# Expert tiles in the order of the strip pairs, with each pair's combination placed between the tiles

## The chip, the cores and the metric

The kernel runs on one core of a Trainium2 chip. The metric is the device time of one execution in microseconds. The engines are TensorE (PE; PEld is its weight load), VectorE (DVE), ScalarE (ACT), GpSimd (POOL) and SyncE (SP). SP, ACT and POOL issue DMAs; 16 DMA engines carry them out.

## The reference

One block of a network on x of 8 images, 128 channels, 56 x 56 pixels, fp32: neighbourhood attention with a residual, then a mixture of experts with a residual.

```python
x = x + _L0_conv_ref(_ln_c(x), ...)              # 7x7 neighbourhood attention, 16 heads
t = _to_tokens(x)                                # (8, 3136, 128)
t = t + _L0_ffn_ref(_ln_t(t), ...)
# _L0_ffn_ref: 8 experts, hidden width 512, the two best per token
topk_p, topk_i = jax.lax.top_k(softmax(x_flat @ W_router), 2);  topk_p /= topk_p.sum(-1)
for e in range(8):
    y = relu(x_flat @ W1[e] + b1[e]) @ W2[e] + b2[e]
    out = out + combine[:, e:e + 1] * y          # combine is zero where e was not chosen
```

There are 25088 tokens, so 50176 rows of expert work.

## The kernel before

**First block: attention and routing.** The image is worked off in 56 pairs of strips of 4 rows, 448 pixels (tokens) each. Behind the attention of a pair its 448 tokens are routed: top two experts, shares, and the place of each row in the expert's own region of `xrows` in DRAM (region e starts at e x CAP). `cap` carries the next free place of each expert from pair to pair, in two buffers. GpSimd scatters the rows (bf16 high and low halves, share, destination) by indirect DMA. When the last pair is through, `tables` (L850 and after) makes on one partition, on VectorE, the tables of the tiles: `e_tab`, the expert of each of NT = 105 tiles of T = 512 rows, and `b_tab`, the row of `xrows` at which it begins. The tiles go expert by expert; an expert's last tile is filled up with null rows, and tiles beyond the last expert's are null tiles (DUMMY = 7 places). `splits` (L876 and after) then makes the low halves of the weights, two VectorE operations of 128 x 4096. A barrier ends the block.

**Second block: the experts, then the combination.** `moe_tiles` runs a body over the 105 tiles on each engine: 8 tiles written out, a hardware loop (`Fori`) of 8 tiles a trip with the tile number in a register, and the last tile written out. The helper `early(i, n)` drops waits of the first tiles.

- SP, per tile: reads `b_tab`, waits until tile i-4 has had its first product, issues the transposing load `xT` (L1228), the `meta` load (shares and destinations, L1231, after the scatters of tile i-8), and through `bring_x1` a chunk of x1 (the residual) every second tile, so that all 56 chunks of 448 tokens lie in SBUF at the end.
- TensorE, step i: `first(i)`, 12 matmuls of 512 columns (L1280) into banks 0 to 3, then `second(i-1)`, 48 of 128 (L1294) into bank 4 or 5.
- ScalarE: relu of tile i, 7 operations (L1404). VectorE, step i: `hidden(i)`, four subtractions and a cast for the low halves (L1329, L1331), then `gated(i-1)`, bias and share (L1336, L1342), which writes `ye`; it waits for the scatters of tile i-5.
- GpSimd: `spread(i)`, four indirect DMAs that scatter the 512 rows of `ye` to `yrows` (L1386). A token's two results have a place each in `yrows`.

After the last tile `out_tiles` runs over CT = 56 chunks. SP waits for all scatters, then fetches two row blocks of 224 KB per chunk, up to 8 chunks ahead (`fetch`, L1260). VectorE adds the two (`add_rows`, L1360), TensorE transposes the sum in four pieces (`turn_out`, L1314, banks 6 and 7), VectorE adds x1 (`add_x1`, L1369), ScalarE issues the store of 224 KB (`store`, L1413). `oo` and `ys` have two buffers each.

Every engine runs its instructions in the order written; semaphores alone tie the engines together. Nothing plans the order.

Of the kernel before, what the change touches and what calls it, by code (L numbers as in the profile page):

```python
# [63 lines left out]
ZR = 8  # L64
# [7 lines left out]
for name_, width_ in (("strict", HALF), ("order", E), ("caps", E), ("dest", 2 * QT), ("ndest", 4 * (E + DUMMY)), ("thr", NTHR),  # L72
                      ("tri", (E + 1) * E), ("iota", NT)):
    TAB[name_] = TABW
    TABW += width_
# [6 lines left out]
WIN_DMAS = 16 * (KW + 2)  # L82
AVW = 66


def build(nc, x, qkv_w_t, rpb, proj_w_t, proj_b, w_router, w1, b1, w2, b2, cst, win, cst2, out):
# [9 lines left out]
    with ExitStack() as ctx:  # L96
# [29 lines left out]
        cap = sb("cap", [HALF, 2, E])  # L126
# [17 lines left out]
        def asb(name, shape, dt=FP32):  # L144
# [88 lines left out]
            r_gap r_gapr r_eg r_share r_gate r_pos r_prod r_idxf r_idx r_cap r_xn r_hi r_lo r_dest r_both r_sc0 r_sc1 w2_in split_h split1 split2 t_ready null_done null_in""".split()  # L233
        s = {n: sem(n) for n in names}

        with nc.Block() as block:
# [196 lines left out]
            def _(pe):  # L433
# [136 lines left out]
                def r_positions(Q, par):  # L570
# [6 lines left out]
                              cap[:, par].unsqueeze(1).to_broadcast([HALF, QT + 1, E]), start=True, stop=False)  # L577
# [39 lines left out]
                for Q in (PAIRS - 2, PAIRS - 1):  # L617
                    for m in sorted(R_STEPS):
                        R_STEPS[m](Q, Q % 2)


            @block.vector
            def _(v):
# [136 lines left out]
                def places(c, par):  # L760
# [3 lines left out]
                    v.tensor_copy(cap[:, 1 - par], bank[6][0:HALF, STRIP + QT * E:STRIP + (QT + 1) * E]).then_inc(s["r_cap"], 1)  # L764
# [75 lines left out]
                spare = near[0:1].rearrange("p a b c k -> p (a b c k)")  # L840
                ind, inds = (spare[:, k * NT * E:(k + 1) * NT * E].rearrange("p (n e) -> p n e", e=E) for k in range(2))
                rest = spare[:, 2 * NT * E:]
                more = rest[:, 0:E * NTHR].rearrange("p (e n) -> p e n", e=E)
                rest = rest[:, E * NTHR:]
                cumw = rest[:, 0:(E + 1) * E].rearrange("p (a b) -> p a b", b=E)
                rest = rest[:, (E + 1) * E:]
                cnt, ntile, step, cum = rest[:, 0:E], rest[:, E:2 * E], rest[:, 2 * E:3 * E], rest[:, 3 * E:4 * E + 1]
                ef, bf = rest[:, 4 * E + 1:4 * E + 1 + NT], rest[:, 4 * E + 1 + NT:4 * E + 1 + 2 * NT]

                def tables():  # L850
                    v.wait_ge(s["r_cap"], PAIRS + 1)
                    v.tensor_copy(n_tab[:], cap[0:1, 0]).then_inc(s["t_ready"], 1)
                    v.tensor_tensor(cnt, cap[0:1, 0], tcol("caps", E, 1), ALU.subtract)
                    v.drain()
                    v.tensor_tensor(more, cnt.unsqueeze(2).to_broadcast([1, E, NTHR]),
                                    tcol("thr", NTHR, 1).unsqueeze(1).to_broadcast([1, E, NTHR]), ALU.is_gt)
                    v.drain()
                    v.tensor_reduce(ntile, more, AX.X, ALU.add)
                    v.drain()
                    v.tensor_tensor(cumw, tcol("tri", (E + 1) * E, 1).rearrange("p (a b) -> p a b", b=E),  # L860
                                    ntile.unsqueeze(1).to_broadcast([1, E + 1, E]), ALU.mult)
                    v.tensor_scalar(step, ntile, -float(T), float(CAP), ALU.mult, ALU.add)
                    v.drain()
                    v.tensor_reduce(cum, cumw, AX.X, ALU.add)
                    v.drain()
                    v.tensor_tensor(ind, tcol("iota", NT, 1).unsqueeze(2).to_broadcast([1, NT, E]),
                                    cum[:, 1:E + 1].unsqueeze(1).to_broadcast([1, NT, E]), ALU.is_ge)
                    v.drain()
                    v.tensor_tensor(inds, ind, step.unsqueeze(1).to_broadcast([1, NT, E]), ALU.mult)
                    v.tensor_reduce(ef, ind, AX.X, ALU.add)  # L870
                    v.drain()
                    v.tensor_reduce(bf, inds, AX.X, ALU.add)
                    v.tensor_scalar(e_tab[:], ef, float(E - 1), None, ALU.min).then_inc(s["t_ready"], 1)
                    v.drain()
                    v.scalar_tensor_tensor(out=b_tab[:], in0=tcol("iota", NT, 1), scalar=float(T), in1=bf,
                                           op0=ALU.mult, op1=ALU.add).then_inc(s["t_ready"], 1)  # L876
# [299 lines left out]
        y0, y1 = (work[0:HALF, k].rearrange("p (r n c) -> p r n c", r=ZR, c=C) for k in range(2))  # L1176
        ys = sb("ys", [HALF, 2, QT, C])
        assert CT == 4 * (NT // MR - 1) + MR
        xo = sb("xo", [C, 3 * (NT // MR - 1) * TOK])
        more_x = held[:, 2 * E * FF:2 * E * FF + (NT // MR - 1) * TOK]  # L1180
        homes = ((xo[:], 3 * (NT // MR - 1)), (more_x, NT // MR - 1), (stage1[:], MR))

        def x1_chunk(c):
            for home, room in homes:
                if c < room:
                    return home[:, c * TOK:(c + 1) * TOK]
                c -= room
# [5 lines left out]
            z_home z_x0 z_x1 z_x2 z_x3 z_x4 z_x5 z_x6 z_x7 z_sum z_t z_out z_store0 z_store1""".split()  # L1193
# [3 lines left out]
        with nc.Block() as block:  # L1197
            RT = CT

            def moe_tiles(eng, body):  # L1200
                for i in range(MR):
                    body(i, i)
                with eng.Fori(MR, NT - MR, MR) as i:
                    for r in range(MR):
                        body(i + r, r)
                body(NT - 1, 0)
            assert NT % MR == 1

            def out_tiles(eng, body):
                for c in range(CT):  # L1210
                    body(c, c % ZR)
            assert CT % ZR == 0

            @block.sync
            def _(sp):
# [8 lines left out]
                def moe(i, r):  # L1224
# [8 lines left out]
                    bring_x1(i, r)  # L1233

                def bring_x1(i, r):
                    trips = NT // MR - 1
                    if isinstance(i, int):
                        if i < MR:
                            sp.dma_start(stage1[:, i * TOK:(i + 1) * TOK], x1[:, (4 * trips + i) * TOK:(4 * trips + i + 1) * TOK])\
                                .then_inc(s["z_home"], 16)  # L1240
                        return
                    trip = (i - r) * (TOK // MR) - TOK
                    if r in (1, 3, 5):
                        at_ = trip * 3 + (r // 2) * TOK
                        sp.dma_start(xo[:, bass.ds(at_, TOK)], x1[:, bass.ds(at_, TOK)]).then_inc(s["z_home"], 16)
                    elif r == 7:
                        sp.dma_start(more_x[:, bass.ds(trip, TOK)], x1[:, bass.ds(trip + 3 * trips * TOK, TOK)])\
                            .then_inc(s["z_home"], 16)
                moe_tiles(sp, moe)
# [69 lines left out]
            def _(v):  # L1319
# [42 lines left out]
                def add_x1(c, r):  # L1362
                    par = r % 2
                    v.wait_ge(s["z_t"], c + 1)
                    if c == 0:
                        v.wait_ge(s["z_home"], 16 * CT)
# [118 lines left out]
```

## Time and profile before

| | us |
|---|---|
| median of 3 runs | 2881.06 (2874.89 to 2892.05) |
| profiled execution | 2888.97 |
| its span | 2887.1 |
| PE busy | 2611.9 (90%) |
| DVE busy | 2207.1 (76%) |
| ACT busy | 2095.4 (73%) |
| POOL busy | 1583.7 (55%) |

The span is from the first to the last record. Busy time is a sum over instructions; matmuls are pipelined, so a busy TensorE is not one at its peak. The granted clock is the part of TensorE's full speed (2.4 GHz) that was granted: 1.00 is full, 0.50 half. In a timeline one row can stand for several like instructions (xN), from the first's start to the last's end, and the bracket tells how long the engine was idle before and what released it.

### The profile page before, as it was taken

How to read it: one execution, taken by the hardware profiler on the slowest of the kernel's cores; microseconds unless marked ns; L12 is line 12 of the kernel's file. 1: busy time of each engine (PE TensorE's matmuls, PEld its weight loads, DVE VectorE, ACT ScalarE, POOL GpSimd, SP SyncE). 2: the span in 40 equal slices, each digit the busy share in tenths (PEclk: the TensorE clock that was granted, in tenths of full speed). 3: DMA queues.
4: the chain of work that ended last, by engine and by line, in shares of the span. 5: the costliest groups of instructions: out<-in, count | busy, mean ns of one | idle time of the engine just before them, and what ended most of it. 6: DMA issues, size and time to landing. Idle time of an engine off the chain costs nothing. (4 is left out here: it accounts for less than half of the span.)

```text
span 2887.1 us, 100193 instructions
## 1 busy us (share of the span) xinstructions
PE 2611.9 (90%) x31450; PEld 2177.2 (75%) x31451; DVE 2207.1 (76%) x11775; ACT 2095.4 (73%) x5724; POOL 1583.7 (55%) x2025
## 2 busy tenths in 40 slices
PE   3789999999999999999999999999939999999733
PEld 2578888888888888888888888888826666677522
DVE  2458888888888888888888888888758888888656
ACT  0358888888888888888888888888837777777500
POOL 2025555555555555555555555556657777777700
PEclk9689999999999999999999999999969999999955
DMA  2476665666666566666656656666475445445398
GB/s 46 105 138 127 130 133 128 134 131 133 132 134 132 130 131 130 130 131 134 132 128 128 129 128 129 133 130 128 108 134 124 116 117 118 114 118 114 91 277 243
DMA packets 713929, 377.36 MB, mean 131 GB/s; under 512 B 422528, under 2 KB 669984, under 8 KB 713504
## 3 DMA queue, kind: packets, MB, share of 16 engines
q1 hardware_dynamic: 660704, 235.97, 44.0%
q10 hardware_dynamic: 24192, 81.67, 8.6%
q0 software_dynamic: 28608, 54.48, 6.3%
q8 instruction: 214, 3.51, 0.6%
q14 instruction: 211, 1.73, 0.2%
HBM read 233.43 MB, written 98.11 MB: 115 GB/s over the span
## 5 line engine op out<-in xcount | busy, mean ns | idle before, releaser
L1060 ACT ACTIVATE pr<-sc,nmx 128x100 f32<-128x100 f32 x3136 | 921.6, 370 | 49.7 <-DVE nmx L681 49.0
L961 POOL TENSOR_TENSOR oml<-om 128x256 f16<-128x256 f32 x784 | 479.9, 612 | 768.2 <-DVE om L709 759.5
L536 PE MATMUL bank<-vwin,pt 100*128 100x65 f32 x6272 | 802.3, 271 | 6.5 <-issue 6.2
L536 PEld LDWEIGHTS bank<-vwin,pt 100*128 100x128 f32 x6272 | 770.5, 194 | 11.6 <-issue 6.8
L681 DVE CUSTOM_DVE_ANT_0 sc<-bank,near 128x100 f32<-128x100 f32 x3136 | 633.6, 257 | 182.9 <-PE bank L513 165.1
L1068 ACT ACTIVATE pt<-bank 100x512 f32<-100x512 f32 x784 | 460.8, 588 | 177.1 <-PE bank L522 168.1
L1404 ACT ACTIVATE work<-bank,b_sb 128x512 f32<-128x512 f32 (+1 forms) x735 | 436.7, 700 | 167.5 <-PE bank L1280 165.7
L1386 POOL DMA_INDIRECT yrows<-ye,meta x420 | 449.7, 1071 | 154.6 <-issue 109.8
L522 PE MATMUL bank<-cst_sb,pr 128*100 128x128 f32 x3136 | 509.9, 286 | 0.0
L929 POOL DMA_INDIRECT xrows<-rows,idx x448 | 433.9, 969 | 114.8 <-issue 74.5
L513 PE MATMUL bank<-kimg,held 64*128 64x100 bf16 (+1 forms) x9408 | 382.6, 214 | 56.8 <-DVE nmx L681 53.6
L513 PEld LDWEIGHTS bank<-kimg,held 64*128 64x128 bf16 (+1 forms) x9408 | 254.0, 95 | 170.0 <-issue 78.1
L1331 DVE TENSOR_TENSOR work<-work 128x512 bf16<-128x512 f32 x420 | 290.2, 691 | 103.4 <-ACT work L1404 93.8
L522 PEld LDWEIGHTS bank<-cst_sb,pr 128*100 128x100 f32 x3136 | 312.3, 129 | 75.3 <-ACT pr L1060 0.3
L709 DVE TENSOR_TENSOR om<-bank,orec 128x256 f32<-128x256 f32 x784 | 332.4, 424 | 26.7
L1280 PE MATMUL bank<-xT,held 128*128 128x512 bf16 x1260 | 291.3, 381 | 49.6 <-DMA xT<-xrows 41.8
L1294 PEld LDWEIGHTS bank<-held,work 128*128 128x128 bf16 x5040 | 290.1, 98 | 24.9 <-issue 0.5
L1294 PE MATMUL bank<-held,work 128*128 x5040 | 298.4, 219 | 0.0
L681 DVE DVE_READ_ACCUMULATOR2_ANT nmx<- 128x1 f32 x3136 | 259.4, 83 | 1.4
L1280 PEld LDWEIGHTS bank<-xT,held 128*128 x1260 | 115.2, 98 | 190.7 <-issue 65.8
L699 DVE TENSOR_TENSOR orec<-bank,rec 128x32 f32<-128x32 f32 x784 | 150.1, 191 | 27.2
L1314 PE MATMUL bank<-cst_sb,ys 112*128 112x112 f32 x224 | 56.5, 407 | 102.7 <-DVE ys L1360 102.7
(132 smaller groups left out, 2990.8 us busy)
## 6 DMA issues: line engine op xcount, KB each, us to landing
vwin<-v_pix SPq DMA_DIRECT2D x1120, 60.5 KB
near<-bias_rows ACTq DMA_DIRECT2D x112, 600.0 KB, 4.8
work<-yrows SPq DMA_DIRECT2D x112, 224.0 KB, 3.9
held<-qring SPq DMA_DIRECT2D x896, 14.0 KB
v_pix<-vrow SPq DMA_DIRECT2D x56, 225.8 KB
xin<-in_x SPq DMA_DIRECT2D x56, 224.0 KB
xres<-in_x SPq DMA_DIRECT2D x112, 112.0 KB
x<-xres SPq DMA_DIRECT2D x112, 112.0 KB
```

Source lines behind the costliest of these rows:

```text
L513: mm = pe.matmul(ps_s[blk][:, t, :], q_, kh_[rows_], start=n == 0, stop=n == 2)
L522: mm = pe.transpose(ps_t[m % 2][0:NKEY, k * 128:(k + 1) * 128], pr[:, ring(m, par), k, :], ident)
L536: mm = pe.matmul(bank[4 + m % 2][:, at:at + 65], pt[:, m % 2, 2 * t + blk, :], vwin[:, st, 2 * u + t, 64 * blk:64 * blk + 65], start=True, ...
L681: i = v.tensor_tensor_reduce(out=sc[:, ring(m, par), k, :], in0=ps_s[k % 2][:, k // 2, :], in1=near[:, st, ct, k, :], scale=-1.0, scalar=- ...
L929: g.indirect_dma_start(out=xrows, out_offset=bass.IndirectOffsetOnAxis(ap=idx[:, par, j, n:n + 1], axis=0), in_=rowsi[:, par, j, n, :], in ...
L961: g.tensor_tensor(oml[:, st, u], om[:, st, u], om_h[:, st, u], ALU.subtract).then_inc(s["oml_done"], 1)
L1060: i = a.activation(pr[:, r, k, :], sc[:, r, k, :], ACT.Exp, bias=nmx[:, r, k:k + 1], scale=-1.0)
L1068: i = a.activation(pt[:, m % 2].rearrange("p a q -> p (a q)"), ps_t[m % 2][0:NKEY, :], ACT.Copy)
L1280: mm = pe.matmul(ps_h[f][:, :], a_[:, w], xT[:, r % XR, part, :], start=n == 0, stop=n == 2)
L1294: mm = pe.matmul(o[:, g * C:(g + 1) * C], a_[:, slot, tok], b_[:, w], start=f == 0 and g == 0 and n == 0, stop=f == FC - 1 and g == 3 and ...
L1386: g.indirect_dma_start(out=yrows, out_offset=bass.IndirectOffsetOnAxis(ap=meta[:, r, q, 1:2].bitcast(U32), axis=0), in_=ye[:, r % XR, q, : ...
L1404: j = a.activation(h[:, slot], ps_h[f][:, :], ACT.Relu, bias=b1_sb[:, bass.ds(e * FC + f, 1)])
```

## The change

The tiles are ordered by the pair in which they begin to fill: `cap` now keeps the free places after every pair, and `tables` computes on 112 partitions, one for each tile, how many tiles every expert has begun after each pair, which pair and expert tile `row` belongs to, and its place. Two transposes on TensorE turn the result into one row. Since a pair adds 896 rows, and eight experts may each have one tile begun but not full, `tiles_started(c)` bounds the tiles begun by pair c, whatever the routing was. `steps` writes out all 105 tiles and AHEAD + 4 = 11 steps more on every engine, and puts chunk c's part of the combination into step `tiles_started(c)` + AHEAD + late, AHEAD being 7. The hardware loop is gone, the store is no longer after all tiles, and x1 is fetched with the two row blocks, four chunks ahead.

```diff
-ZR = 8
+ZR = 4
+def tiles_started(c):
+    return min((2 * TOK * (c + 1) + E * (T - 1)) // T, NT)
+AHEAD = 7
-        cap = sb("cap", [HALF, 2, E])
+        cap = sb("cap", [HALF, B * NPAIR + 1, E])
-                    v.tensor_copy(cap[:, 1 - par], bank[6][0:HALF, STRIP + QT * E:STRIP + (QT + 1) * E]).then_inc(s["r_cap"], 1)
+                    v.tensor_copy(cap[:, c + 1], bank[6][0:HALF, STRIP + QT * E:STRIP + (QT + 1) * E]).then_inc(s["r_cap"], 1)
 # tables(), on VectorE: 31 operations with 15 drains, of which these show the manner
+                    v.tensor_tensor(begun, cap[:], tcol("caps", E, HALF).unsqueeze(1).to_broadcast([HALF, PAIRS + 1, E]), ALU.subtract)
+                    v.tensor_reduce(total, begun, AX.X, ALU.add)
+                    v.tensor_scalar(reached_, total, row, None, ALU.is_le)
...
+                    v.tensor_tensor(res[:, 1:2], oldsum, beyond, ALU.add).then_inc(s["t_rows"], 1)
+                    v.wait_ge(s["t_turned"], 1)
+                    v.tensor_copy(e_tab[:], ps_a[0:1, 0:NT]).then_inc(s["t_ready"], 1)
+                    v.tensor_copy(b_tab[:], ps_a[0:1, 128:128 + NT]).then_inc(s["t_ready"], 1)
 # second block
-            def moe_tiles(eng, body):
-                for i in range(MR):
-                    body(i, i)
-                with eng.Fori(MR, NT - MR, MR) as i:
-                    for r in range(MR):
-                        body(i + r, r)
-                body(NT - 1, 0)
+            def steps(body, *finish):
+                for i in range(NT + AHEAD + 4):
+                    if i < NT:
+                        body(i, i % MR)
+                    for step, late in finish:
+                        for c in range(CT):
+                            if tiles_started(c) + AHEAD + late == i:
+                                step(c, c % ZR)
 # SP
-                    bring_x1(i, r)
+                def fetch(c, r):
+                    n = tiles_started(c)
+                    for k in range(XR):
+                        sp.wait_ge(s[f"m_sc{k}"], 16 * 4 * ((n - k + XR - 1) // XR))
+                    if not early(c, ZR):
+                        sp.wait_ge(s["z_out"], c - ZR + 1)
+                    for j in range(2):
+                        src = bass.AP(yrows.tensor, c * (TOK * C) + j * (NTOK * C), [[QT * C, HALF], [1, QT * C]])
+                        sp.dma_start(y01[:, r, j].rearrange("p n c -> p (n c)"), src).then_inc(s[f"z_x{r}"], 16)
+                    sp.dma_start(xo[:, r], x1[:, c * TOK:(c + 1) * TOK]).then_inc(s[f"z_x{r}"], 16)
+                steps(moe, (fetch, 0))
 # TensorE, VectorE, GpSimd, ScalarE
-                out_tiles(pe, turn_out)
+                steps(tile, (turn_out, 1))
-                out_tiles(v, combine)
-                add_x1(CT - 1, ZR - 1)
+                steps(tile, (add_rows, 0), (add_x1, 2))
-                moe_tiles(g, spread)
+                steps(spread)
-                out_tiles(a, store)
+                steps(moe, (store, 3))
```

## Rows read from the trace of the kernel before

**Rows 1.** Windows: stretch, length, busy time (instructions) by engine, granted clock, DMA share, GB/s.
```profile
core 0: us, PE busy (x) PEld busy (x) DVE busy (x) ACT busy (x) POOL busy (x), PEclk, DMA share, GB/s
...
144.00:180.00 36.00, 29.80 (x327) 25.78 (x326) 20.35 (x131) 20.00 (x60) 8.32 (x13) 0.89 0.87 164
...
2160.00:2187.00 27.00, 26.79 (x307) 19.43 (x304) 23.05 (x37) 20.87 (x36) 20.89 (x21) 1.00 0.67 142
2231.00:2710.00 479.00, 472.10 (x5215) 335.03 (x5213) 384.12 (x609) 361.50 (x609) 373.00 (x348) 1.00 0.49 116
...
2741.00:2887.00 146.00, 56.48 (x224) 37.07 (x224) 85.93 (x112) 0.00 (x0) 0.00 (x0) 0.50 0.86 260
```

**Rows 2.** Timeline of TensorE, tiles: start, length, engine, line, operation, count, idle before.
```profile
2145.22 6.90 PE L1280 MATMUL bank<-xT,held 128*128 128x512 bf16 x24 [41.83 <-DMA xT<-xrows]
...
2154.91 2.75 PE L1280 MATMUL bank<-xT,held 128*128 128x512 bf16 x12
...
2181.35 2.76 PE L1280 MATMUL bank<-xT,held 128*128 128x512 bf16 x12
...
2716.04 2.76 PE L1280 MATMUL bank<-xT,held 128*128 128x512 bf16 x12
```

**Rows 3.** Timeline of TensorE in the attention, four transposes and what follows.
```profile
2073.34 0.64 PE L522 MATMUL bank<-cst_sb,pr 128*100 128x128 f32 x4
2073.82 0.37 PE L536 MATMUL bank<-vwin,pt 100*128 100x65 f32 x2
```

**Rows 4.** Timeline of the combination, its first fetches and its last chunks.
```profile
2737.78 8.31 SPq L1260 DMA_DIRECT2D work<-yrows  x17
2741.14 0.69 DVE L1360 TENSOR_TENSOR ys<-work 112x512 f32<-112x512 f32 x1 [15.29 <-DMA work<-yrows]
...
2880.03 0.68 DVE L1360 TENSOR_TENSOR ys<-work 112x512 f32<-112x512 f32 x1
2880.68 0.97 DVE L1369 TENSOR_TENSOR oo<-bank,stage 128x448 f32<-128x448 f32 x1
...
2881.58 0.68 DVE L1360 TENSOR_TENSOR ys<-work 112x512 f32<-112x512 f32 x1
...
2882.30 1.01 PE L1314 MATMUL bank<-cst_sb,ys 112*128 112x112 f32 x4 [0.53 <-DVE ys L1360]
2883.68 0.94 DVE L1369 TENSOR_TENSOR oo<-bank,stage 128x448 f32<-128x448 f32 x1 [0.55 <-DMA out<-oo]
```

**Rows 5.** Timeline of VectorE in the written-out tiles, from one ye to the next.
```profile
2178.14 0.69 DVE L1342 TENSOR_TENSOR ye<-bank,meta 128x512 f32<-128x512 f32 x1
...
2180.65 0.69 DVE L1331 TENSOR_TENSOR work<-work 128x512 bf16<-128x512 f32 x1 [0.47 <-issue]
...
2183.30 0.69 DVE L1342 TENSOR_TENSOR ye<-bank,meta 128x512 f32<-128x512 f32 x1
```

**Rows 6.** Timelines of VectorE and GpSimd between the blocks.
```profile
2109.25 0.15 DVE L852 CAST n_tab<-cap 1x8 int32<-1x8 f32 x1
...
2117.65 4.41 DVE L879 TENSOR_TENSOR held<-stage,held 128x4096 bf16<-128x4096 f32 x1
...
2117.66 9.54 POOL L929 DMA_INDIRECT xrows<-rows,idx  x1 [0.30 <-issue]
...
2131.22 0.93 POOL L929 DMA_INDIRECT xrows<-rows,idx  x1 [0.30 <-issue]
```

**Rows 7.** Groups by line of the loop, then timeline of scatters in one tile.
```profile
L1386 POOL DMA_INDIRECT yrows<-ye,meta x380 | 407.9, 1073 | 115.9 <-issue 100.0 <-DVE ye L1342 15.9
...
2304.18 0.96 POOL L1386 DMA_INDIRECT yrows<-ye,meta  x1 [0.31 <-issue]
...
2305.34 0.68 DVE L1331 TENSOR_TENSOR work<-work 128x512 bf16<-128x512 f32 x1
2305.45 1.41 POOL L1386 DMA_INDIRECT yrows<-ye,meta  x1 [0.30 <-issue]
```

More of the change, by code:

```diff
@@ L71 @@
 TABW = 0
-for name_, width_ in (("strict", HALF), ("order", E), ("caps", E), ("dest", 2 * QT), ("ndest", 4 * (E + DUMMY)), ("thr", NTHR),
-                      ("tri", (E + 1) * E), ("iota", NT)):
+for name_, width_ in (("strict", HALF), ("order", E), ("caps", E), ("dest", 2 * QT), ("ndest", 4 * (E + DUMMY)),
+                      ("tri", E * E), ("row", 1)):
     TAB[name_] = TABW
@@ L838, in _ @@
                             work(Q, Q % 2)
[L840 to L846, printed above, removed]
@@ L847, in _, with room @@
-                cnt, ntile, step, cum = rest[:, 0:E], rest[:, E:2 * E], rest[:, 2 * E:3 * E], rest[:, 3 * E:4 * E + 1]
-                ef, bf = rest[:, 4 * E + 1:4 * E + 1 + NT], rest[:, 4 * E + 1 + NT:4 * E + 1 + 2 * NT]
+                spare = near[0:HALF].rearrange("p a b c k -> p (a b c k)")
+                at_ = 0
+                def room(*shape):
+                    nonlocal at_
+                    n = int(np.prod(shape))
+                    part = spare[:, at_:at_ + n]
+                    at_ += n
+                    return part.rearrange("p (a b) -> p a b", b=shape[1]) if len(shape) == 2 else part
@@ L850, in tables @@
+                begun, fresh, part_ = room(PAIRS + 1, E), room(PAIRS, E), room(PAIRS, E)
+                total, reached_, now = room(PAIRS + 1), room(PAIRS + 1), room(PAIRS)
+                new, old, rank_, sel, place, squares = room(E), room(E), room(E), room(E), room(E), room(E, E)
+                oldsum, nth, beyond = room(1), room(1), room(1)
+                res = room(2)
+                row = tcol("row", 1, HALF)
                 def tables():
                     v.wait_ge(s["r_cap"], PAIRS + 1)
-                    v.tensor_copy(n_tab[:], cap[0:1, 0]).then_inc(s["t_ready"], 1)
@@ new lines, in tables @@
+                    v.drain()
+                    v.tensor_reduce(rank_, squares, AX.X, ALU.add)
+                    v.tensor_tensor(nth, row, oldsum, ALU.subtract)
+                    v.scalar_tensor_tensor(out=place, in0=tcol("order", E, HALF), scalar=float(CAP), in1=place,
+                                           op0=ALU.mult, op1=ALU.add)
+                    v.drain()
+                    v.tensor_scalar(sel, rank_, nth, None, ALU.is_equal)
+                    v.drain()
+                    v.tensor_tensor(sel, sel, new, ALU.mult)
@@ L1174, in build @@
         ye = sb("ye", [128, XR, 4, C])
-        y0, y1 = (work[0:HALF, k].rearrange("p (r n c) -> p r n c", r=ZR, c=C) for k in range(2))
+        y01 = sb("y01", [HALF, ZR, 2, QT, C])
         ys = sb("ys", [HALF, 2, QT, C])
[L1178 to L1187, printed above, removed]
+        xo = sb("xo", [C, ZR, TOK])
         oo = sb("oo", [C, 2, TOK])
@@ L1315, in turn_out, with tile @@
                     mm.then_inc(s["z_t"], 1)
-                out_tiles(pe, turn_out)
+                def tile(i, r):
+                    moe(i, r)
+                    if i == NT - 1:
+                        last = pe.value_load(e_tab[0:1, NT - 1:NT], min_val=0, max_val=E - 1)
+                        second(NT - 1, r, last)
+                steps(tile, (turn_out, 1))
             @block.vector
@@ L1405, in moe @@
                         j.then_inc(s["m_hf"], 1)
-                moe_tiles(a, moe)
                 def store(c, r):
```

110 lines of the change are left out of this document (45 added, 65 removed).

## The prediction

> **What bounds the kernel now.** I read the windows by stage first, then the timeline of each engine inside a stage, then the groups by line. The windows show three stages behind the attention: the expert tiles, a gap, the combination. In the tiles TensorE is busy 472.10 of 479 us at a granted clock of 1.00, VectorE 384.12, ScalarE 361.50, GpSimd 373.00, and the DMA engines have half their time free (0.49). In the combination TensorE's clock is 0.50, ScalarE and GpSimd compute nothing, and the DMA share is 0.86 [rows 1]: 38.5 MB (two row blocks of 224 KB in, one of 224 KB out, 56 times) pass while nothing else happens. So the last stage is bound by transfers, the one before by TensorE, and each leaves free what the other needs.
>
> The order of the tiles I follow by the starts of the first product (L1280). S0 is 2145.22, S2 (tile 2) 2154.91, S7 2181.35, S104, the last tile, 2716.04 [rows 2]. S2 to S104 are 102 steps in 561.1 us, 5.50 us each. Tiles 2 to 7 come from the eight tiles written out in front of the loop, with fixed addresses and fixed semaphore counts: five steps in 26.44 us, 5.29 each. From S104 to the end of the span at 2887.1 are 171.1 us.
>
> **The change part by part.** The fixed bound n(c) = min((896(c+1) + 4088) // 512, 105) gives n(0) = 9, n(49) = 95, n(50) = 97, n(55) = 105. SP's fetch of chunk c stands at step n+7, VectorE's sum of rows there too, TensorE's turn at n+8, VectorE's last sum at n+9, ScalarE's store at n+10. The first chunk begins at step 16, and turns of 50 chunks (c = 0 to 49) stand at steps up to 103, so before S104 or inside its predecessor; six remain.
>
> *The loop goes, every step is written out.* TensorE's step falls from 5.50 to the 5.29 of the written-out tiles [rows 2]: 102 x 5.29 = 539.6 us. If the loop was not what made the difference it stays at 5.50.
>
> *The turn on TensorE.* Four fp32 transposes per chunk go between second products. At the full clock the nearest row is the attention's four transposes of 128 columns, whose successor starts 0.48 us after them [rows 3]; in the combination the same turn of 112 columns spans 1.01 us at half clock [rows 4]. Bounds 0.42 (0.48 by columns) and 1.01; I take 0.48, since the clock in the tiles is 1.00. 50 x 0.48 = 24.0 us, all on the path: TensorE has no idle time to put it in.
>
> *The sums on VectorE.* The row sum starts 0.65 us before the last sum, and that 0.90 before the next row sum [rows 4]: 1.55 per chunk, 0.89 per step at 1.75 steps per chunk. A written-out step takes VectorE 5.16 us from ye to ye, of which 0.47 is waiting [rows 5]: 4.69 of its own. 4.69 + 0.89 = 5.58. TensorE's new step is 5.29 + 0.48 / 1.75 = 5.56. That is no cover to spare: they stand level. The delay is not direct, since a second product uses what VectorE made a step earlier, but jitter will not be absorbed any more. I add 0.08 us to each of the 89 steps from 16 on, 7 us (bounds 0, if VectorE only fills its waits, and 0.3 a step, if the two take turns: 27).
>
> *SP, ScalarE, GpSimd queues.* SP loses the x1 loads and gains three DMA issues per chunk, with waits; what stands behind them is the next tile's transposing load. The fetch at step n+7 wants the scatters of tile n-1 landed. The last tile began at 2716.04 and its scatters had landed when the first fetch left at 2737.78, 21.7 us later [rows 2, 4]; SP gets to that fetch when tile n+3 has had its first product, four steps and some 2.8 us after tile n-1 began, 24.8 us. 3 us to spare, and behind it the loads run three tiles ahead: nothing. The store is one issue on ScalarE; SP's issue of a plain load of the same size, the nearest there is, is bounded above by 8.31 / 17 = 0.49 us [rows 4], and ScalarE is busy 361.50 of 479 us, 4.15 of a step of 5.50 [rows 1]: nothing. DMA: 0.86 x 146 = 126 us of engine time spread over 500 us adds 0.25 to 0.49; in the written-out tiles, with an x1 load in each, the share was already 0.67 and TensorE was busy 26.79 of 27 us [rows 1]. Hidden.
>
> *The tables.* Between 2109.25 and 2117.65 VectorE makes the tables in 8.4 us, then two weight splits take 4.41 each; a GpSimd scatter that began with them lasted 9.54 us, and GpSimd ended at 2132.15 [rows 6]. The new tables have 31 VectorE operations for 13, most of them shorter, and a trip through TensorE: between 8.4 and, by their number, 20 us; I take 13. The splits move back by 4 to 5 us, but in that time GpSimd gets three more scatters done ahead of the block, and so finishes about when it did. I take +1 us (bounds -5 and +4).
>
> *The tail.* Behind S104 the last fetch is again bound by the last scatter: 21.7 us [rows 2, 4]. Landing 3.4 (2737.78 to 2741.14), row sum to turn 0.72, turn to last sum at best 1.1, and from the start of the last sum to the end 3.4 (2883.68 to 2887.1): 30.3, with some slack of 0.1, 30.4 for 171.1 [rows 4]. The earlier five chunks go in the shadow of the last scatters. Bounds 25 (GpSimd without its backlog) and 42.
>
> **The sum.** Switch +1.0; S2 to S104 539.6 + 24.0 + 7.0 = 570.6 for 561.1, +9.5; tail 30.4 for 171.1, -140.7. Together -130.2: the span goes from 2887.1 to 2756.9, the execution from 2888.97 to 2758.8. That execution was 7.9 us over the median of the runs, 2881.06; with the same difference the median becomes 2751.
>
> **The rivals.**
>
> *GpSimd becomes the bound.* A scatter takes 0.96 us, with 0.30 before it, but 1.41 when it starts 0.11 us after a VectorE subtraction of two SBUF tiles; the one beside both splits took 9.54 [rows 6, 7]. On the mean of the loop a scatter and its gap are 1.073 + 0.305, 5.51 us for four: already level with the step. The row sum is one more operation with two SBUF inputs, 0.68 us long. If two scatters per tile meet such an operation instead of one, GpSimd needs 4 x 1.26 + 2 x 0.44 = 5.93 per tile against the 5.59 which my sum leaves it (from 2160 to the last landing less 1.3, over 105): 105 x 0.34 = 36 us more, 2787. For it: the operation is there and VectorE's gaps close up. Against: one hit per tile is what 105 tiles show, and a longer step gives more room. Chance 0.27.
> The Trainium skill ("SBUF — State Buffer", section "Who interferes with whom") says that a Vector instruction with two SBUF inputs and a GpSimd instruction that reads SBUF exclude each other for the whole instruction, while one with a single SBUF input does not. By that rule the row sum joins the blockers and the last sum, which reads PSUM and one SBUF tile, does not; the 1.41 and 9.54 us rows agree with it [rows 6, 7].
>
> *The loop was not the cause of 5.50.* Then the step stays and 102 x 0.21 = 21 us return, less the jitter term, which would be covered: about 2768. Against it stand the five written-out steps; for it, that GpSimd was not yet behind in those. Chance 0.13.
>
> *TensorE's clock falls.* The turn waits for a VectorE sum of the same or the previous step, and the engines stand level; if TensorE now stops a little in each step, it may be granted less. Between 144 and 180 us, when it was busy 29.80 of 36 us, the clock was 0.89 [rows 1]. Slower than before begins where the 89 steps lose 130 us, 1.46 each: at a step of 7.1, a clock of 0.79 throughout. At 0.7 the step is 5.56 / 0.7 = 7.9, 205 us more, 2956. Against it: 98.6% busy now, and a second product's inputs are ready a step ahead. Chance 0.04.
> The Trainium skill ("TensorE: Matmul & The Clock Gate", section "A second HAM failure mode: psum-queue depth-cycling") tells of a kernel in which short idle times between groups of matmuls made the clock go to and fro; in the tiles of this trace no such thing shows, the clock is 1.00 [rows 1].
>
> *The combination does not come forward.* If scatters land later than the bound of seven tiles assumes, fetches queue up and run after the tiles as now; only the loop's 21 us are won, 2860. Against: 3 us of slack and a wait that delays only SP. Chance 0.03.
>
> **How the numbers follow.** The forecast, TensorE's own time with little lost, has 0.53: 2751. Its bounds are 2728 (turns 0.42, no jitter, tail 25, switch -5) and about 2775. The range reaches up over the GpSimd rival with its switch term to 2795 and leaves out the clock, the combination left behind, and the worst third of the GpSimd rival: under 0.2. A measurement of this kernel can tell 0.5% from no change, 14 us. Faster: 0.53 + 0.27 + 0.13 and a third of the last rival, 0.94; same 0.02; slower 0.04.
>
> **What would show it.** Right: starts of L1280 5.3 us apart up to tile 15 and 5.5 to 5.7 after; a TensorE clock of 1.0 to the last tile; about 30 us from the last first product to the end; five or six store issues behind the last tile. GpSimd the bound: scatters longer than 1.1 us on the mean, a growing distance from ye to its scatter, and VectorE waiting at ye for yrows. The loop innocent: 5.5 us also in tiles 8 to 15. The prediction is wrong if the steps exceed 6.1 us, or if more than ten chunks are stored after the last tile.

## The result and the profile after

The changed kernel takes 2808.96 us (median of 4 runs, 2804.26 to 2813.35), the kernel before 2886.56 us beside it (4 runs): a ratio of 0.9718, 95% interval [0.9666, 0.9771]. The forecast was 2751, its range 2728 to 2795. The sign is right; the time lies above the range, close to the GpSimd rival's 2787. The profiled execution took 2813.35 us, its span 2811.3. Ratios and intervals, here and below, leave out the few executions that ran over 1.5% longer than the fastest of their kernel.

The page of the changed kernel: busy times, the chain that ended last by engine, the group of GpSimd's scatters (count | busy us, mean ns | idle before).
```profile
PE 2572.9 (92%) x31348; PEld 2164.0 (77%) x31452; DVE 2195.2 (78%) x11792; ACT 2096.0 (75%) x5723; POOL 1655.4 (59%) x2025
...
POOL 8%; PE 6%; DMA 3%; issue 3%; DVE 3%; ACT 0%; DVEq 0%; SPq 0%; POOLq 0%; ACTq 0%
...
L1403 POOL DMA_INDIRECT yrows<-ye,meta x420 | 519.2, 1236 | 154.8 <-issue 114.3
```
GpSimd has taken the largest share of the chain. A scatter lasts 1.236 us on the mean where it lasted 1.073 [rows 7]. All scatters issue 0.30 us apart and last 0.96 us undisturbed, so 420 need 529 us. What lies above 0.96 us, summed over all, I call the stretch. It is 47 us in the kernel before and 116 us here. The first scatter starts at 2152.87, the last ends at 2799.77: 647 us, which is 529 + 116 with 2 us left for every other cause. From its first scatter on, GpSimd did nothing else.

The windows of the changed kernel (stretch, length, busy time by engine, granted clock, DMA share, GB/s):
```profile
2160.00:2187.00 27.00, 26.73 (x299) 19.56 (x304) 22.77 (x37) 20.79 (x35) 21.06 (x20) 1.00 0.48 99
2231.00:2710.00 479.00, 435.25 (x4770) 318.60 (x4844) 394.51 (x628) 323.37 (x544) 386.47 (x304) 0.98 0.73 169
2768.00:2811.00 43.00, 13.68 (x131) 10.23 (x129) 17.97 (x25) 4.16 (x7) 24.46 (x25) 0.63 0.43 142
```
In the same stretch of the tiles [rows 1] TensorE has fallen from 472.10 us busy to 435.25; with VectorE at 394.51 and GpSimd at 386.47 (0.30 us of issue per scatter not counted) no engine looks full. The granted clock is 0.98 and the DMA share 0.73.

The starts of the first product (timeline of TensorE, changed kernel), to be read against [rows 2]:
```profile
2149.41 2.54 PE L1299 MATMUL bank<-xT,held 128*128 128x512 bf16 x11
2154.68 2.54 PE L1299 MATMUL bank<-xT,held 128*128 128x512 bf16 x11
2159.95 2.54 PE L1299 MATMUL bank<-xT,held 128*128 128x512 bf16 x11
...
2762.05 2.54 PE L1299 MATMUL bank<-xT,held 128*128 128x512 bf16 x11
...
2767.10 0.55 PE L1329 MATMUL bank<-cst_sb,ys 112*128 112x112 f32 x4
2767.71 0.59 PE L1299 MATMUL bank<-xT,held 128*128 128x512 bf16 x2
```
A step without a turn takes 5.27 us, an undisturbed one with a turn 5.66 (2762.05 to 2767.71). Between them stand longer ones, up to 10.6 us. From the first tile (2139.06) to the last (2767.71) are 628.7 us, where the prediction's terms give 580.3; from there to the end 43.6, where they give 30.4.

One step, timeline of VectorE and then of GpSimd in the changed kernel (start, length; in brackets the idle time before and its releaser):
```profile
2400.92 0.69 DVE L1363 TENSOR_TENSOR ye<-bank,meta 128x512 f32<-128x512 f32 x1 [1.88 <-DMA yrows<-ye,meta]
2401.53 0.68 DVE L1384 TENSOR_TENSOR ys<-y 112x512 f32<-112x512 f32 x1
2402.13 0.96 DVE L1391 TENSOR_TENSOR oo<-bank,xo 128x448 f32<-128x448 f32 x1
2403.01 1.87 DVE L1352 TENSOR_TENSOR work<-work 128x512 bf16<-128x512 f32 x3
2404.80 0.42 DVE L1350 CAST work<-work 128x512 bf16<-128x512 f32 x1
2405.25 0.69 DVE L1352 TENSOR_TENSOR work<-work 128x512 bf16<-128x512 f32 x1
2406.01 0.70 DVE L1357 TENSOR_TENSOR bank<-bank,b2b 128x512 f32<-128x512 f32 x1
```
```profile
2400.69 0.96 POOL L1403 DMA_INDIRECT yrows<-ye,meta  x1 [0.30 <-issue]
2401.95 1.09 POOL L1403 DMA_INDIRECT yrows<-ye,meta  x1 [0.30 <-DVE ye L1363]
2403.35 2.70 POOL L1403 DMA_INDIRECT yrows<-ye,meta  x1 [0.30 <-issue]
2406.36 0.96 POOL L1403 DMA_INDIRECT yrows<-ye,meta  x1 [0.30 <-issue]
```
The scatter that starts at 2403.35, inside the first of four subtractions, ends at 2406.05, 0.11 us after the last of them (2405.94). It has waited for all four and the cast between them, not for the one that it met. In the kernel before VectorE waited 0.25 to 0.47 us for a relu between subtractions; a scatter came through after one, 1.41 us [rows 7]. No scatter to `yrows` lasted over 1.8 us there; here 49 do, up to 3.5.

A run without a pause does not do this by itself. Another step of the changed kernel, timeline of VectorE and then of GpSimd, has a last sum in front of its subtractions and no row sum:
```profile
2438.74 0.99 DVE L1391 TENSOR_TENSOR oo<-bank,xo 128x448 f32<-128x448 f32 x1
2439.64 1.89 DVE L1352 TENSOR_TENSOR work<-work 128x512 bf16<-128x512 f32 x3
2441.44 0.42 DVE L1350 CAST work<-work 128x512 bf16<-128x512 f32 x1
2441.90 0.69 DVE L1352 TENSOR_TENSOR work<-work 128x512 bf16<-128x512 f32 x1
```
```profile
2440.18 0.98 POOL L1403 DMA_INDIRECT yrows<-ye,meta  x1 [0.31 <-issue]
2441.46 1.24 POOL L1403 DMA_INDIRECT yrows<-ye,meta  x1 [0.30 <-issue]
```
The run is as long, 2.95 us, and the scatter that starts 0.54 us into it passes in 0.98 us. Counted over the trace, all 49 scatters over 1.8 us lie in the 50 steps that have a row sum. These steps hold 89 of the 116 us of stretch, 1.79 each; the 55 others have 0.48 each, as in the kernel before (0.45). In 30 of the 55 every relu had ended more than 0.1 us before its subtraction, so that VectorE waited for none, and no scatter lasted over 1.5 us. Of the 50 steps with a row sum 48 are of that kind too, and each has a long scatter. Where in the run a scatter starts does not decide: of those that start in the first 1.1 us of such runs all 40 with a row sum ahead are long, and none of the 29 without. So a run without a pause goes with a long wait only where a row sum stands ahead of it in the step.

### The profile page after: what moved, and what is told of

It is laid out like the page before. It is cut to its first block and busy times, and to the rows that moved or that the text cites. A ratio compares the mean times of both kernels' runs of the same rounds, so it can differ in the third digit from the quotient of the medians.

```text
span 2811.3 us, 98036 instructions
## 1 busy us (share of the span) xinstructions
PE 2572.9 (92%) x31348; PEld 2164.0 (77%) x31452; DVE 2195.2 (78%) x11792; ACT 2096.0 (75%) x5723; POOL 1655.4 (59%) x2025
## 5 line engine op out<-in xcount | busy, mean ns | idle before, releaser
L1403 POOL DMA_INDIRECT yrows<-ye,meta x420 | 519.2, 1236 | 154.8 <-issue 114.3
L1299 PE MATMUL bank<-xT,held 128*128 128x512 bf16 x1156 | 280.6, 394 | 44.1 <-DMA xT<-xrows 24.5
L1352 DVE TENSOR_TENSOR work<-work 128x512 bf16<-128x512 f32 x420 | 276.6, 691 | 36.7 <-ACT work L1421 30.8
L1299 PEld LDWEIGHTS bank<-xT,held 128*128 x1260 | 121.3, 101 | 174.5 <-issue 57.8
L706 DVE RECIPROCAL rec<-bank 128x4 f32<-128x4 f32 x784 | 139.4, 178 | 0.9 <-PE bank L545 0.6
```

The lines of the kernel that those rows point to most:

```text
L1299: mm = pe.matmul(ps_h[f][:, :], a_[:, w], xT[:, r % XR, part, :], start=n == 0, stop=n == 2)
L1403: g.indirect_dma_start(out=yrows, out_offset=bass.IndirectOffsetOnAxis(ap=meta[:, r, q, 1:2].bitcast(U32), axis=0), in_=ye[:, r % XR, q, : ...
```

## The experiments

Each kernel is the changed one but for its edit, except e10_psum_before. S is the time from the first tile's start to the last's, the tail what follows; S, tail and scatters are those of the profiled execution. Each ratio is to the kernel before as it ran beside that kernel (medians 2880 to 2892 us). Kernels with one run have no interval; of these the trace is read, and the time only roughly.

| kernel | median us | ratio to before | S us | tail us | stretch us | scatters over 1.8 us |
|---|---|---|---|---|---|---|
| before | 2886.56 | | 570.8 | 171.1 | 47 | 0 |
| changed | 2808.96 | 0.9718 [0.9666, 0.9771] | 628.7 | 43.6 | 116 | 49 |
| e1_short_rows | 2791.21 (one run) | | 606.2 | 41.7 | 93 | 45 |
| e2_short_x1 | 2759.5 (one run) | | 572.9 | 43.4 | 62 | 13 |
| e3_little_traffic | 2798.42 (one run) | | 613.2 | 42.9 | 103 | 50 |
| e4_psum_relu | 2756.9 | 0.9560 [0.9515, 0.9606] | 584.5 | 32.5 | 2 | 0 |
| e5_late1 | 2810.22 | 0.9741 [0.9705, 0.9777] | 621.6 | 44.1 | 111 | 51 |
| e6_at_end | 2880.69 (one run) | | 554.7 | 174.3 | 46 | 0 |
| e7_psum_late1 | 2768.07 | 0.9603 [0.9558, 0.9647] | 583.0 | 30.9 | 1 | 0 |
| e8_x1_between | 2834.74 (one run) | | 631.7 | 45.3 | 121 | 45 |
| e9_ye8 | 2799.44 | 0.9727 [0.9645, 0.9808] | 604.5 | 50.5 | 99 | 37 |
| e10_psum_before | 2872.56 | 0.9945 [0.9908, 0.9983] | 566.1 | 162.1 | 0 | 0 |
| e11_drains | 2851.81 | 0.9872 [0.9839, 0.9905] | 672.3 | 35.4 | 41 | 0 |
| e12_f3_psum | 2784.15 | 0.9643 [0.9568, 0.9719] | 590.2 | 42.5 | 76 | 35 |

### Which of the added things does it?

```diff
 # e1_short_rows: the row sum over 8 of 128 columns
-v.tensor_tensor(ys[:, c % 2], y01[:, r, 0], y01[:, r, 1], ALU.add)
+v.tensor_tensor(ys[:, c % 2, :, 0:8], y01[:, r, 0, :, 0:8], y01[:, r, 1, :, 0:8], ALU.add)
 # e2_short_x1: the last sum over 32 of 448 tokens: all three operands [:, :, 0:8]
 # e3_little_traffic: fetches, x1 loads and stores of 16 columns instead of 448 or 512
```


> Leaves out most of the row sum: VectorE adds 8 of 128 columns per token, about 0.17 us instead of 0.68; every wait, transfer and transpose stays. Theory 1 (VectorE comes late by the length of both sums, its subtractions and the cast then run without a gap, and one scatter per chunk is shut out for the whole run): a third of the lateness goes, the stretch of the scatters beyond 0.96 us falls from 116 us to about 85, S0 to S104 from 629 us to about 600, execution about 2780. Rival A (the row sum is itself the blocker, as the prediction's rival had it): stretch back to about 50 us, S0 to S104 about 575, execution about 2750. Rival B (the transfers of the combination hold up the scatters): no change, 2805 to 2815.

> Leaves out most of the last sum: VectorE adds x1 for 32 of 448 tokens, about 0.25 us instead of 0.96; the rest as after. The last sum has one input in PSUM and one in SBUF. Theory 1 (lateness makes the gap-free run): nearly half of the lateness goes, stretch from 116 us to about 75, S0 to S104 about 595, execution about 2775. Rival A (the row sum is the blocker): no change, 2805 to 2815. Rival B (transfers): no change. Rival C (VectorE's own work is the bound): its step falls by 0.4 us, S0 to S104 about 590.

> Leaves out the data of the combination: row blocks, x1 and stores are cut to 16 columns (from 512 and 448), with the same number of DMAs, the same waits, sums and transposes. Theory 1 and rivals A and C: scatters as stretched as before (105 to 125 us), S0 to S104 620 to 635 us, execution 2800 to 2812, the few us less from the tail. Rival B (transfers hold up the scatters or their landing): stretch falls to about 50 us or VectorE's wait at ye goes, S0 to S104 about 575, execution about 2750.

Traffic is not the cause: with a DMA share of 0.44 instead of 0.73 in the tiles the stretch is still 103 us. The length of the row sum is not the cause either. Shortening it (0.19 us instead of 0.68) takes 23 us of stretch away, and 44 of the 45 scatters over 1.8 us still lie in steps with a row sum. Shortening the last sum (0.21 instead of 0.97), which has one input in PSUM, takes 54. What the two have in common is VectorE's time. With the last sum short VectorE is early enough to wait for a relu again, up to 0.47 us between two subtractions, and it does so in 44 of the 50 steps with a row sum; 13 scatters over 1.8 us are left. With the row sum short it waits in 8 such steps, in the changed kernel in 2.

### The scatters freed from VectorE

```diff
 # e4_psum_relu: the fp32 relu stays in its PSUM bank; cast and subtraction read it there
-pe.wait_ge(s["m_hf"], FC * (i - 1) + f + 1)
+pe.wait_ge(s["m_hl"], FC * (i - 1) + f + 1)
-v.tensor_copy(hh[:, slot], hf[:, slot]).then_inc(s["m_hh"], 1)
+v.tensor_copy(hh[:, slot], bank[f][:, :]).then_inc(s["m_hh"], 1)
-v.tensor_tensor(hl[:, slot], hf[:, slot], hh[:, slot], ALU.subtract)
+v.tensor_tensor(hl[:, slot], bank[f][:, :], hh[:, slot], ALU.subtract)
```


> Computes the same, but ScalarE leaves the fp32 relu in its PSUM bank, and VectorE's four subtractions and the cast read it there: each subtraction then has one input in SBUF instead of two. TensorE's next first product waits for the subtraction instead of the relu. Theory 1 (GpSimd is shut out by VectorE operations with two SBUF inputs): stretch falls from 116 us to below 40 (row sums are left), VectorE no longer waits for yrows at ye, steps with a turn 5.7 us, S0 to S104 570 to 585, execution 2745 to 2765, about 2% faster than after. Rivals B (transfers) and C (VectorE's own work): no change or worse, 2805 to 2830, since VectorE's work stays and the bank is held longer.

The stretch is gone and 52 us with it: 2756.9, within 6 us of the forecast for a kernel whose TensorE is the bound. S is 584.5 for the forecast's 580.3, the tail 32.5 for 30.4. Page and window of this kernel:
```profile
PE 20%; DVE 1%; issue 1%; ACT 0%; DMA 0%; POOL 0%; SPq 0%; POOLq 0%; ACTq 0%; DVEq 0%
...
L1403 POOL DMA_INDIRECT yrows<-ye,meta x420 | 404.3, 963 | 213.0 <-issue 125.4
```
```profile
2231.00:2710.00 479.00, 467.17 (x5185) 342.34 (x5268) 451.01 (x688) 349.11 (x593) 324.77 (x338) 1.00 0.80 188
```
The chain that ended last is TensorE's, and VectorE is busier than in the changed kernel, 451.01 of 479 us for 394.51. So VectorE standing level with TensorE costs little by itself, as the forecast had it (0.08 us a step); what costs is that it shuts GpSimd out. The step shown has a row sum and a last sum in front. But for the cast (0.68 us for 0.42) VectorE's operations are as long and as close together as in the changed kernel, so it is the place of one operand of the subtractions and the cast that decides:
```profile
2403.49 1.88 DVE L1352 TENSOR_TENSOR work<-bank,work 128x512 bf16<-128x512 f32 x3
2405.29 0.68 DVE L1350 CAST work<-bank 128x512 bf16<-128x512 f32 x1
2406.01 0.69 DVE L1352 TENSOR_TENSOR work<-bank,work 128x512 bf16<-128x512 f32 x1
```
```profile
2404.11 0.96 POOL L1403 DMA_INDIRECT yrows<-ye,meta  x1 [0.30 <-issue]
2405.38 0.95 POOL L1403 DMA_INDIRECT yrows<-ye,meta  x1 [0.30 <-issue]
```
The Trainium skill ("SBUF — State Buffer", section "Who interferes with whom") says that a Vector instruction contends with one of GpSimd that reads SBUF when both its inputs lie in SBUF, and not when one at most does and it runs outside the two-port modes. This pair of kernels agrees, 116 us of stretch against 2.

```diff
 # e10_psum_before: the same edit, alone, on the kernel before
```


> The edit of e4_psum_relu alone, on the kernel before. Theory (there GpSimd is not the bound: its 4 x 1.26 + 0.45 = 5.49 us per tile only happen to be near the step of 5.50, which the loop on TensorE sets): the lengthening of the scatters goes from 47 us to below 3, the step stays at 5.48 to 5.52, the median within 0.3% of before. Rival (GpSimd's 5.49 us per tile set the step of before, and the loop is innocent): the step falls to 5.27 to 5.32 and the median by 18 to 24 us, to 0.992 to 0.994 of before.

The same edit is worth 0.55% there, [0.17, 0.92]; in the profile 5 us of S and 9 of the tail. The stretch is 0, but the step only falls from 5.49 to 5.44 (S over 104). Neither expectation is met in full: the step falls a little below the theory's 5.48 and stays far above the rival's 5.32. GpSimd was close to being the bound before, and was not.

### Is it the place of the combination, or the order of VectorE's work?

```diff
 # e6_at_end: the combination behind the tiles again, order and steps as changed
-AHEAD = 7
+AHEAD = 105
 # e5_late1: last sum a step earlier, so that the two sums of a chunk lie closer
-steps(tile, (add_rows, 0), (add_x1, 2))
+steps(tile, (add_rows, 0), (add_x1, 1))
 # e7_psum_late1: e4_psum_relu and e5_late1 together
 # e8_x1_between: the last sum between the second and the third subtraction
+                        if f == 1:
+                            for c in range(CT):
+                                if tiles_started(c) + AHEAD + 2 == i:
+                                    add_x1(c, c % ZR)
```


> VectorE's last sum moves from two steps behind the row sum to one (the store from three to two), so the two sums of neighbouring chunks mostly fall into different steps. Nothing is added or left out. Theory 1 (the lateness of one step lets the subtractions run without a gap): the largest lateness falls from 1.55 to about 0.9 us, stretch of the scatters from 116 us to 60 to 95, S0 to S104 from 629 us to 590 to 610, execution 2765 to 2790. Rival C (VectorE's own work is the bound): the work is the same, no change, 2800 to 2815.

> The lead of seven tiles becomes 105, so every chunk's combination stands behind the last tile; the tile order, the written-out steps and the tables stay. Theory 1: without the sums VectorE waits for ScalarE between subtractions again, stretch 40 to 60 us, S0 to S104 565 to 580 us (steps of 5.3 to 5.6). Rival D (the tiles in pair order or written out are slower by themselves): steps of about 6, S0 to S104 above 600. The execution is longer either way, about 2930, since the x1 loads now also stand behind the tiles.

> The relu left in PSUM (as in e4) and the last sum one step earlier (as in e5), both together. Theory 1: the scatters are free already, so only VectorE's lateness falls; TensorE, which in e4 waited some 18 us beyond 5.27 per step and 0.39 per turn, gets part of it back: S0 to S104 570 to 585, execution 2740 to 2757. If the early last sum makes VectorE wait for the turn, it is slower than e4, 2757 to 2775.

> The last sum, which reads PSUM and one SBUF tile, moves from in front of a step's subtractions to between the second and the third. VectorE's work and lateness in the step are the same, but a gap-free run of operations with two SBUF inputs or a cast is at most two or three long. Theory 1: no scatter above 2.3 us, stretch from 116 us to 50 to 85, S0 to S104 585 to 605, execution 2765 to 2790. Rival C (VectorE's own work): no change, 2800 to 2815. Rival A' (the lateness alone, not the unbroken run, matters): no change.

Without sums between the tiles (e6_at_end) the stretch is 46 us, as in the kernel before, and steps deep in the tiles take 5.27 us (timeline of TensorE):
```profile
2402.19 2.54 PE L1299 MATMUL bank<-xT,held 128*128 128x512 bf16 x11
2407.46 2.54 PE L1299 MATMUL bank<-xT,held 128*128 128x512 bf16 x11
2412.73 2.54 PE L1299 MATMUL bank<-xT,held 128*128 128x512 bf16 x11
2418.00 2.54 PE L1299 MATMUL bank<-xT,held 128*128 128x512 bf16 x11
```
So neither the new order of the tiles nor the written-out steps are at fault, and the hardware loop made most of the difference between 5.50 and 5.27 us (0.05 was the scatters', by e10_psum_before). The execution, 2880.69 us in one run, was expected at 2930. Already here GpSimd falls 14 us behind, since 5.04 + 46 / 105 = 5.48 per tile is more than 5.27. VectorE then stops at `ye`, and behind that its subtractions run without a pause too: in 38 of the 105 steps every relu had ended more than 0.1 us before. Timelines of VectorE and GpSimd in such a step:
```profile
2561.93 1.88 DVE L1352 TENSOR_TENSOR work<-work 128x512 bf16<-128x512 f32 x3
2563.73 0.47 DVE L1350 CAST work<-work 128x512 bf16<-128x512 f32 x1
2564.24 0.69 DVE L1352 TENSOR_TENSOR work<-work 128x512 bf16<-128x512 f32 x1
```
```profile
2562.26 1.19 POOL L1403 DMA_INDIRECT yrows<-ye,meta  x1 [0.30 <-DVE ye L1363]
```
The scatter starts 0.33 us into the run, where the one of 2.70 us started in the changed kernel (0.34), and lasts 1.19. No scatter of the 38 steps lasts over 1.5 us: without a row sum a run with no pause costs no more than the steps of the kernel before.

My first reading, that the two sums in one step make VectorE late and that spreading them would help, fell: e5_late1 and e8_x1_between leave the stretch at 111 and 121 us, and with the stretch gone (e7_psum_late1) the place of the last sum brings nothing. (The profiled execution of e8 is 21 us longer than that of the changed kernel; 17 of them lie ahead of its first tile, in the attention, which is the same code.) Moving the last sum leaves the row sums where they were: all 45 scatters over 1.8 us of e8 lie in the 50 steps with a row sum, and 45 of the 51 of e5. The other six of e5 lie in steps with a last sum alone, so a row sum is not always needed.

### Does lateness feed itself, or does a full VectorE suffice?

```diff
 # e9_ye8: eight ye buffers for four, a semaphore for each (its other uses likewise)
-ye = sb("ye", [128, XR, 4, C])
+ye = sb("ye", [128, MR, 4, C])
 # e11_drains: behind each subtraction
+                        v.drain()
 # e12_f3_psum: e4's edit for the last of the four relus alone (f == FC - 1)
```


> The changed kernel with eight buffers for ye instead of four, and a semaphore for each, so that VectorE waits at ye only when GpSimd is some eight tiles behind. Theory (lateness feeds itself: GpSimd four tiles behind stops VectorE at ye, VectorE then finds its four relus ready and runs its subtractions without a pause, which shuts the scatters out longer): the waits at ye for yrows fall from 78 us to below 30, the lengthening of the scatters beyond 0.96 us from 116 to below 70, first to last first product from 629 to below 600 us, the median to 2770 to 2790. Rival (the runs are long by the order of the work alone, six operations behind each row sum): the lengthening stays at 100 to 120 us and GpSimd still needs 531 + 110 us from its first scatter to its last; the last first product comes up to 20 us earlier, the tail is as much longer, the median stays at 2800 to 2815.

> The changed kernel with a drain of VectorE behind each of its four subtractions per tile: nothing is read from another place, only a short pause stands between the operations. Theory (a scatter waits for the end of the whole run of two-input operations, not of one): the lengthening of the scatters beyond 0.96 us falls from 116 to below 40 us, no scatter lasts over 1.8 us, and the median comes to 2750 to 2780 although VectorE has 420 instructions more. Rival (what counts is the total time of such operations, or a pause of a drain is too short for a scatter to start): the lengthening stays above 90 us and the median at 2800 to 2830.

> The changed kernel with one of a tile's four relus, the last, left in its PSUM bank; its cast and its subtraction read it there, the other three subtractions keep two SBUF inputs. VectorE has the same operations in the same places and, by the cast from PSUM (0.68 us for 0.43), 0.25 us more to do per tile. Theory (a scatter waits for the rest of the run of two-input operations that it meets, so the length of the run counts): the run of 3.2 us becomes one of 2.1, 2.8 with a row sum in front; the lengthening beyond 0.96 us falls from 116 to 45 to 75 us, GpSimd's 531 + 60 over 105 tiles are 5.63 per tile, level with TensorE's 5.56, and the median comes to 2760 to 2785; hardly a scatter over 2.8 us. Rival (one run of any length costs a tile's scatters about as much, and only its total absence helps): the lengthening stays at 95 to 120 us and the median at 2795 to 2815.

VectorE's waits at `ye` for `yrows` (78 us in the changed kernel) vanish with eight buffers. Groups of VectorE in the tiles of the changed kernel, then of e9_ye8 (idle before | releasers at the end):
```profile
L1352 DVE TENSOR_TENSOR work<-work 128x512 bf16<-128x512 f32 x416 | 273.9, 691 | 36.5 <-ACT work L1421 30.8 <-issue 1.4
...
L1363 DVE TENSOR_TENSOR ye<-bank,meta 128x512 f32<-128x512 f32 x102 | 70.5, 692 | 79.3 <-DMA yrows<-ye,meta 72.9
```
```profile
L1352 DVE TENSOR_TENSOR work<-work 128x512 bf16<-128x512 f32 x415 | 279.3, 694 | 72.8 <-ACT work L1421 64.3 <-issue 2.7
...
L1363 DVE TENSOR_TENSOR ye<-bank,meta 128x512 f32<-128x512 f32 x102 | 70.6, 692 | 13.7 <-DVE bank L1357 0.5
```
The waits for relus double, from 30.8 to 64.3 us, and the stretch falls, but only to 99 us: the feedback accounts for 17 of the 69 us that were added. GpSimd, now up to 26 us behind, still took 630 us from first scatter to last, 529 + 99 and 2; S is shorter and the tail longer. Its 2799.44 lies between what the two theories expected, nearest the rival; the interval of its ratio takes in that of the changed kernel, so no gain in time is shown.

A pause behind each subtraction (e11_drains) does to the scatters nearly what was expected: none over 1.8 us, stretch 41 for below 40. In the steps with a row sum it falls from 1.79 to 0.35 us each, in the others it stays, 0.43 for 0.48. Timelines of VectorE and GpSimd in that kernel:
```profile
2407.44 2.24 DVE L1352 TENSOR_TENSOR work<-work 128x512 bf16<-128x512 f32 x3
2409.77 0.43 DVE L1350 CAST work<-work 128x512 bf16<-128x512 f32 x1
2410.23 0.69 DVE L1352 TENSOR_TENSOR work<-work 128x512 bf16<-128x512 f32 x1
2411.83 0.70 DVE L1358 TENSOR_TENSOR bank<-bank,b2b 128x512 f32<-128x512 f32 x1 [0.91 <-issue]
```
```profile
2408.07 0.96 POOL L1404 DMA_INDIRECT yrows<-ye,meta  x1 [0.30 <-issue]
2409.34 1.17 POOL L1404 DMA_INDIRECT yrows<-ye,meta  x1 [0.30 <-issue]
2410.81 0.96 POOL L1404 DMA_INDIRECT yrows<-ye,meta  x1 [0.30 <-issue]
```
Three subtractions take 2.24 us for 1.87, so a pause of some 0.18 us each is enough to let a waiting scatter in. But the time expected for it was wrong: a full VectorE cannot pay for pauses. With 4 x 0.18 us and mostly 0.8 to 0.9 us of idle behind the last drain its step becomes 672.3 / 104 = 6.46 us, VectorE leads the chain (11%), and the kernel takes 2851.81.

With one relu of four in PSUM (e12_f3_psum) the run of operations with all inputs in SBUF is 1.9 us for 2.9 (2403.01 to 2405.94 above), no scatter lasts over 2.6 us and the stretch is 76: just above what the run-length theory expected (45 to 75), the time (2784.15) just inside. VectorE has more to do than in the changed kernel, so its load is not what helped. But there are also fewer such operations, and their total falls by the same third as the stretch, so e12 does not tell the length of the run from the sum of it. e11 does: there every operation is left, nearly as many scatters are stretched (120 for 131), and the mean falls from 0.88 to 0.33 us.

## Why the prediction was wrong

**What held.** The loop: 5.27 us against the 5.29 taken. The turn: 5.66 - 5.27 = 0.39 against 0.48. The tables: 12.0 us (2102.92 to 2114.91) against 13, the switch +0.2 against +1.0; the attention before them, the same code, ended 6 us earlier in this execution. SP, the stores and the DMA queues were hidden (e3_little_traffic gains 15 us in S, and 13 us of that are stretch; the rest was not separated). The granted clock was 0.98 in the tiles. The jitter: S of e4_psum_relu is 4 us over the forecast's.

**The step that failed** is "The sums on VectorE". It found VectorE at 5.58 us per step against TensorE's 5.56, charged TensorE 0.08 us a step for it, and charged GpSimd nothing: the forecast left GpSimd at 5.59 us per tile, and it took 5.04 + 116 / 105 = 6.14. What was added lies in the 50 steps with a row sum, 89 us of stretch; the 55 others cost what they cost before. In those 50 steps VectorE's waits are gone and a row sum stands in front, and a scatter that starts beside the subtractions ends behind the last of them. In the changed kernel 131 scatters are stretched, 0.88 us each on the mean; before it was 119, 0.40 each.

**The rival that happened** was GpSimd as the bound, with 0.27, at 2787. It named the right operation, the row sum, and not what it does: it is not one more operation to wait for, it goes with a wait for the whole run. So the count, two hits per tile, was too high (131 in 105 tiles), and the price, 0.44 us a hit, too low by half. It had 5.93 per tile for the 6.14 measured; 105 x 0.21 = 22 us more than 2787 are 2809, the time measured, though an agreement that close is partly luck. The argument against it, one hit per tile in 105 tiles, held a count and a price from a VectorE that still had pauses. A longer wait stood in the rows all the same: the scatter beside the two splits took 9.54 us, the whole run of two operations of 4.41 [rows 6]. I read it as two long operations, not as one run. The signs named for this rival came: 1.236 us a scatter on the mean, VectorE waiting 78 us at `ye`, GpSimd up to 18 us behind it.

**The tail**, 43.6 against 30.4, is the same error: GpSimd was 13.5 us behind at the last tile (5.9 in the kernel before); with 4.7 (e4_psum_relu) the tail is 32.5.

**How the causes stand.** Shown: the stretch sets the time (e4, and 529 + stretch in the changed kernel and e9), SBUF inputs of the subtractions and the cast make it (e4), and the long waits need a run without a pause (e11; and e2, where most of the pauses are back). Shown by counting steps, and by no run of its own: a row sum ahead of the run goes with them, 49 of 49 in the changed kernel, and none in the 38 runs without a pause of e6. That a short last sum helps more than a short row sum fits both: it brings the pauses back (e2), and a row sum of 0.19 us still stands in front (e1). Not settled is what it is about the row sum, its two SBUF inputs or something that comes with it: no run gives it one input in PSUM, and in e5 six long waits do without it.

e4_psum_relu is the best kernel here: 2756.9 us, 0.9560 [0.9515, 0.9606] of the kernel before. What bounds it is TensorE.

## What to carry to other kernels

When work is added to an engine that had short waits, ask who used those waits. A neighbour that contends with it may pay not for the one operation that it meets but for the whole run up to the next pause, so its price must be sized with the engine full; a price that was read while the engine still paused can be too low. Then count the price by kinds of steps and not as a mean over all: here half of the steps paid nothing more. The cure was not to move work or to add pauses but to have one operand of the long-running operations lie in PSUM, where it had been anyway.

## What was not expected of the hardware

- A GpSimd scatter that meets back-to-back VectorE operations with two SBUF inputs can wait for the whole run and end 0.11 us after it (2.70 us at 2403.35; up to 3.5 us). The operations start 0.60 us apart and are recorded as 0.69 long, so they overlap. A pause of some 0.18 us between them sufficed to prevent it (e11).
- Beside equal runs without a row sum ahead a scatter never lasted over 1.5 us in the changed kernel and in e6: the one of 1.19 us in e6 ends at 2563.45, while the third subtraction runs.
- A cast of 128x512 from fp32 to bf16 takes 0.42 us from SBUF and 0.68 us from PSUM; the subtraction takes 0.69 us from either.
- In e11 VectorE is idle mostly 0.8 to 0.9 us between the last drain of a step and the next operation, in front of which a register is loaded; in the changed kernel that place costs 0.06 us on the median. Which of the two, the drain or the load behind it, takes the time was not tested.
